# Sums of NF4 code steps in SBUF: five of seven by accumulating DMAs from GpSimd instead of VectorE adds

## The edit

The bounds are paired anew. Pairs 0 and 1 of each piece are summed by VectorE, as before; pairs 2 to 6, all with a remainder that is added and not subtracted, are added by DMAs from GpSimd's queue with an accumulating write, SBUF to SBUF, one for each half. The single bound and the first pair become one VectorE instruction, and the separate first step is gone: all values are in units of the single bound's step, and the block's maximum is multiplied by that step once (a small VectorE instruction). A DMA waits for its remainder and for the sum of the same half before it. The remainders get four buffers, the counts stay at three; a remainder's buffer is free when its add has ended or its DMA has landed. The one late piece in the tail keeps all its adds on VectorE.

```diff
--- before.py
+++ after.py
@@ -132,13 +132,14 @@
 PIECES = len(QBLOCKS)
 assert QBEGIN[-1] == DOWN_BLOCKS + (NF - 1) * TILE_BLOCKS
 SINGLE = 0
-PAIRS = ((1, 2, 6.638447284698486, 4.553654193878174), (3, 4, 9.517281532287598, 3.7328245639801025),
-         (5, 6, 10.824067115783691, 1.9927657842636108), (7, 9, -6.107574462890625, 1.7430212497711182),
-         (8, 10, -5.822126388549805, 2.200141191482544), (11, 12, -8.900681495666504, 4.965147018432617),
-         (13, 14, -4.57265043258667, 4.439239978790283))
+PAIRS = ((2, 3, 8.311455726623535, 4.323230266571045), (4, 6, 5.288699626922607, 1.7407680749893188),
+         (1, 14, -0.6792963743209839, 1.085199236869812), (5, 13, -1.2809038162231445, 1.3233482837677002),
+         (7, 9, -6.107574462890625, 1.7430212497711182), (8, 10, -5.822126388549805, 2.200141191482544),
+         (11, 12, -8.900681495666504, 4.965147018432617))
 HALVES = 2
 LEVELS = HALVES * len(PAIRS)
-RING = 3
+RING, COUNTS = 4, 3
+BY_VECTOR = 2
 
 QSTEPS = 13
 QFIRST = 5
@@ -154,34 +155,42 @@
 
 
 
-    def __init__(self, nc, stack, name, pieces, ring, w=None):
+    def __init__(self, nc, stack, name, pieces, ring, by_vector, w=None):
         def sb(n, s, d=F32):
             return stack.enter_context(nc.sbuf_tensor(f"{name}_{n}", s, d))
 
         def sem(n):
             return stack.enter_context(nc.semaphore(f"{name}_{n}"))
 
-        self.pieces, self.ring = pieces, ring
+        self.pieces, self.ring, self.by_vector = pieces, ring, by_vector
+        self.counts = min(ring, COUNTS)
         self.total = LEVELS * len(pieces)
         most, bufs = max(pieces), min(2, len(pieces))
         half = -(-most // HALVES) * BLK
         self.bufs = bufs
         self.w = w or sb("w", [P, bufs, most * BLK])
         self.acc = sb("acc", [P, bufs, most * BLK])
-        self.count = sb("count", [P, ring, half], mybir.dt.int8)
+        self.count = sb("count", [P, self.counts, half], mybir.dt.int8)
         self.left = sb("left", [P, ring, half])
-        self.max, self.safe, self.inv = sb("max", [P, bufs, most]), sb("safe", [P, most]), sb("inv", [P, most])
+        self.max, self.unit = sb("max", [P, most]), sb("unit", [P, bufs, most])
+        self.safe, self.inv = sb("safe", [P, most]), sb("inv", [P, most])
         self.ld, self.st = ([sem(f"{n}{i}") for i in range(bufs)] for n in ("ld", "st"))
-        self.seq, self.norm, self.first, self.done = (sem(n) for n in ("seq", "norm", "first", "done"))
+        self.seq, self.norm, self.done = (sem(n) for n in ("seq", "norm", "done"))
+        self.landed = [sem(f"landed{h}") for h in range(HALVES)]
         self.counted, self.left_ok, self.added = (sem(n) for n in ("counted", "left_ok", "added"))
         code = np.array(NF4, np.float32)
         self.bound = (code[:-1] + code[1:]) * np.float32(0.5)
         self.step = code[1:] - code[:-1]
-        self.both = [float(self.step[i] + self.step[j]) for i, j, _, _ in PAIRS]
-        self.larger = [float(max(self.step[i], self.step[j])) for i, j, _, _ in PAIRS]
+        one = float(self.step[SINGLE])
+        self.both = [float(self.step[i] + self.step[j]) / one for i, j, _, _ in PAIRS]
+        self.larger = [float(max(self.step[i], self.step[j])) / one for i, j, _, _ in PAIRS]
         for i, j, slope, _ in PAIRS:
             assert (self.step[i] >= self.step[j]) == (slope > 0)
-        self.base = float(np.float32(float(code[0]) + sum(b for b, p in zip(self.both, PAIRS) if p[2] > 0)))
+        self.one = one
+        self.base = float(code[0]) / one + sum(b for b, p in zip(self.both, PAIRS) if p[2] > 0)
+        assert all(slope < 0 for _, _, slope, _ in PAIRS[by_vector:])
 
     def cols(self, n):
         return self.pieces[n] * BLK
@@ -195,13 +204,29 @@
         at = -(-self.pieces[n] // HALVES) * BLK
         return t[:, n % self.bufs, 0:at] if h == 0 else t[:, n % self.bufs, at:self.cols(n)]
 
-    def slot(self, t, m):
+    def slot(self, t, m, ring):
         n, h = m // LEVELS, m % LEVELS % HALVES
         first = -(-self.pieces[n] // HALVES) * BLK
-        return t[:, m % self.ring, 0:first if h == 0 else self.cols(n) - first]
+        return t[:, m % ring, 0:first if h == 0 else self.cols(n) - first]
 
     def pair(self, m):
         return m % LEVELS // HALVES
+    def adds(self, m):
+        return m // LEVELS * HALVES * self.by_vector + min(m % LEVELS, HALVES * self.by_vector)
+    def landings(self, h, m):
+        n, rest = divmod(m, LEVELS)
+        return 16 * (n * (len(PAIRS) - self.by_vector) + max(0, (rest + 1 - h) // HALVES - self.by_vector))
+    def summed(self, eng, m):
+        if self.pair(m) < self.by_vector:
+            eng.wait_ge(self.added, self.adds(m + 1))
+        else:
+            eng.wait_ge(self.landed[m % HALVES], self.landings(m % HALVES, m + 1))
 
     def blocks(self, t, n):
         return self.whole(t, n).rearrange("p (b k) -> p b k", k=BLK)
@@ -218,55 +243,64 @@
 
     def scale(self, dve, n):
 
-        b, most = self.pieces[n], self.max[:, n % self.bufs, 0:self.pieces[n]]
+        b, unit = self.pieces[n], self.unit[:, n % self.bufs, 0:self.pieces[n]]
+        most = self.max[:, 0:b]
         dve.wait_ge(self.ld[n % self.bufs], 16 * (n // 2 + 1))
+        dve.tensor_reduce(most, self.blocks(self.w, n), AX_X, ALU.max, apply_absolute_value=True).then_inc(self.seq, 1)
+        dve.wait_ge(self.seq, 4 * n + 1)
+        dve.scalar_tensor_tensor(out=self.safe[:, 0:b], in0=most, scalar=0.0, in1=most, op0=ALU.is_equal, op1=ALU.add).then_inc(self.seq, 1)
         after(dve, self.done, n - 1)
-        dve.tensor_reduce(most, self.blocks(self.w, n), AX_X, ALU.max, apply_absolute_value=True).then_inc(self.seq, 1)
-        dve.wait_ge(self.seq, 3 * n + 1)
-        dve.scalar_tensor_tensor(out=self.safe[:, 0:b], in0=most, scalar=0.0, in1=most, op0=ALU.is_equal, op1=ALU.add).then_inc(self.seq, 1)
-        dve.wait_ge(self.seq, 3 * n + 2)
+        dve.tensor_scalar(unit, most, self.one, None, ALU.mult).then_inc(self.seq, 1)
+        dve.wait_ge(self.seq, 4 * n + 2)
         after(dve, self.norm, n)
         dve.reciprocal(self.inv[:, 0:b], self.safe[:, 0:b]).then_inc(self.seq, 1)
 
     def normalise(self, pool, n):
 
         piece = self.blocks(self.w, n)
-        pool.wait_ge(self.seq, 3 * (n + 1))
+        pool.wait_ge(self.seq, 4 * (n + 1))
         pool.tensor_tensor(piece, piece, self.per_block(self.inv, n), ALU.mult).then_inc(self.norm, 1)
-    def first_step(self, dve, n):
-        dve.wait_ge(self.norm, n + 1)
-        after(dve, self.st[n % self.bufs], 16 * (n // 2))
-        dve.tensor_scalar(self.whole(self.acc, n), self.whole(self.w, n), float(self.bound[SINGLE]), float(self.step[SINGLE]),
-                          ALU.is_gt, ALU.mult).then_inc(self.first, 1)
 
     def count_of(self, act, m):
 
         n, (_, _, slope, offset) = m // LEVELS, PAIRS[self.pair(m)]
         if m % LEVELS < HALVES:
             act.wait_ge(self.norm, n + 1)
-        after(act, self.left_ok, m - self.ring + 1)
-        act.activation(self.slot(self.count, m), self.half(self.w, m), ACT.Relu, bias=offset, scale=slope).then_inc(self.counted, 1)
+        after(act, self.left_ok, m - self.counts + 1)
+        act.activation(self.slot(self.count, m, self.counts), self.half(self.w, m), ACT.Relu, bias=offset, scale=slope).then_inc(self.counted, 1)
 
     def left_of(self, act, m):
 
         act.wait_ge(self.counted, m + 1)
-        after(act, self.added, m - self.ring + 1)
-        act.activation(self.slot(self.left, m), self.slot(self.count, m), ACT.Relu,
+        if m >= self.ring:
+            self.summed(act, m - self.ring)
+        act.activation(self.slot(self.left, m, self.ring), self.slot(self.count, m, self.counts), ACT.Relu,
                        bias=self.both[self.pair(m)], scale=-self.larger[self.pair(m)]).then_inc(self.left_ok, 1)
 
     def add(self, dve, m):
-        acc = self.half(self.acc, m)
-        dve.wait_ge(self.first, m // LEVELS + 1)
+        n, p, acc, left = m // LEVELS, self.pair(m), self.half(self.acc, m), self.slot(self.left, m, self.ring)
         dve.wait_ge(self.left_ok, m + 1)
-        after(dve, self.added, m - HALVES + 1)
-        dve.tensor_tensor(acc, acc, self.slot(self.left, m), ALU.subtract if PAIRS[self.pair(m)][2] > 0 else ALU.add).then_inc(self.added, 1)
+        if p == 0:
+            dve.wait_ge(self.norm, n + 1)
+            after(dve, self.st[n % self.bufs], 16 * (n // 2))
+            dve.scalar_tensor_tensor(out=acc, in0=self.half(self.w, m), scalar=float(self.bound[SINGLE]), in1=left,
+                                     op0=ALU.is_gt, op1=ALU.subtract).then_inc(self.added, 1)
+        elif p < self.by_vector:
+            dve.wait_ge(self.added, self.adds(m - HALVES + 1))
+            dve.tensor_tensor(acc, acc, left, ALU.subtract if PAIRS[p][2] > 0 else ALU.add).then_inc(self.added, 1)
+    def add_by_dma(self, pool, m):
+        if self.pair(m) >= self.by_vector:
+            pool.wait_ge(self.left_ok, m + 1)
```

(19 more changed lines are left out.)

## The program it belongs to

```python
x = L0_attn_hidden_states                       # (4, 512, 512) f32
xn = _layernorm(x, axis=-1)
s = _L0_attn_ref(xn, ...)                       # state-space mixer: 64 heads of 64, 8 groups, conv of 4 taps
g = _silu(_L0_ffn_ref(xn, w1, w2, w3))          # w1, w2, w3 (1376 x 512) go through NF4 first
x = x + s * g
xn = _layernorm(x, axis=-1)
s = _L1_attn_ref(xn, ...)
g = _silu(_L1_ffn_ref(xn, ...))                 # 16 experts, top 2
x = x + s * g

def nf4_quant_dequant(w):
    flat = w.reshape(-1, 64)
    absmax = jnp.max(jnp.abs(flat), axis=1, keepdims=True)
    normalized = flat / jnp.where(absmax == 0, 1.0, absmax)
    bounds = (NF4_CODE[:-1] + NF4_CODE[1:]) * 0.5
    idx = jnp.searchsorted(bounds, normalized)
    return (NF4_CODE[idx] * absmax).reshape(shape)
```

## Where the time went without the edit

| | us |
|---|---|
| median of 3 runs | 620.24 (619.01 to 623.9) |
| profiled execution | 622.1 |
| span of the profiled core (the slowest of 8; 614.0 to 620.3) | 620.3 |
| busy: PE, DVE, ACT, POOL | 503.4, 515.5, 360.8, 197.1 |
| mean granted TensorE clock, core 0 | 0.909 |

### Its profile

The page is one execution under the profiler, slowest core; times in us unless marked ns, Lnnn a source line. Parts: engine busy times, 40 slices in busy tenths (PEclk is TensorE's granted clock), DMA queues, the critical chain, the costliest instruction groups (busy, mean ns, idle before and its releaser), DMA issues. The chain is left out here.

```text
span 620.3 us, 6984 instructions; the slowest of 8 cores (614.0 to 620.3 us)
## 1 busy us (share of the span) xinstructions
PE 503.4 (81%) x2320; PEld 332.4 (54%) x2320; DVE 515.5 (83%) x642; ACT 360.8 (58%) x481; POOL 197.1 (32%) x120
## 2 busy tenths in 40 slices
PE   4856777879979998987979889877694859884996
PEld 4433335536635643653564465455372759873984
DVE  4548799999999999999999999999978545576543
ACT  2428678547457764866746756665673337973311
POOL 2200524531350432434153234026114050676100
PEclk9959899979889898999979979978696979997799
DMA  7905405714940951492392159034036598700000
GB/s 193 311 2 153 161 3 193 176 55 98 246 159 5 273 165 59 119 299 91 90 259 93 75 180 254 1 135 137 0 127 213 139 272 247 246 5 0 1 1 34
DMA packets 30866, 81.72 MB, mean 132 GB/s; under 512 B 4832, under 2 KB 10592, under 8 KB 29424
## 3 DMA queue, kind: packets, MB, share of 16 engines
q1 hardware_dynamic: 28672, 66.11, 36.2%
q10 hardware_dynamic: 2160, 15.17, 7.2%
HBM read 72.56 MB, written 8.72 MB: 131 GB/s over the span
## 5 line engine op out<-in xcount | busy, mean ns | idle before, releaser
L1123 PE MATMUL m_p_in<-m_xn,m_w 128*128 128x512 f32 (+2 forms) x640 | 242.4, 533 | 38.9 <-DVE m_cv L684 38.2
L1123 PEld LDWEIGHTS m_p_in<-m_xn,m_w 128*128 128x128 f32 x640 | 128.9, 208 | 130.4 <-issue 119.8
L263 DVE TENSOR_TENSOR q_acc<-q_acc,q_left 128x1024 f32<-128x1024 f32 (+2 forms) x112 | 173.7, 1555 | 10.5 <-ACT q_left L255 10.5
L255 ACT ACTIVATE q_left<-q_count 128x1024 f32<-128x1024 int8 (+2 forms) x112 | 113.2, 1021 | 38.9 <-DVE q_acc L263 37.4
L249 ACT ACTIVATE q_count<-q_w 128x1024 int8<-128x1024 f32 (+2 forms) x112 | 112.4, 1011 | 0.0
L684 DVE SCALAR_TENSOR_TENSOR m_cv<-m_p_in,m_cp,m_cv 128x511 f32<-128x511 f32 (+2 forms) x144 | 96.3, 693 | 5.2 <-ACT m_cv L944 4.9
L944 ACT ACTIVATE m_cv<-m_p_in,m_cp 128x512 f32<-128x512 f32 (+1 forms) x48 | 35.4, 738 | 73.3 <-PE m_p_in L1123 73.3
L602 POOL TENSOR_TENSOR m_exc<-m_exc,m_cv 128x1024 f32<-128x1024 f32 x16 | 42.7, 2671 | 85.5 <-ACT m_cv L952 85.5
L1123 PE MATMUL m_p_ou<-m_ow,m_y 128*128 128x512 f32 x128 | 60.9, 620 | 3.9 <-DVE m_y L785 3.0
L615 POOL TENSOR_TENSOR m_sq<-m_y 128x1024 f32<-128x1024 f32 x8 | 22.1, 2756 | 125.4 <-DVE m_y L769 125.4
L1123 PEld LDWEIGHTS m_p_ou<-m_ow,m_y 128*128 128x128 f32 x128 | 25.5, 202 | 33.1 <-issue 32.6
(11 more groups left out here) (182 smaller groups left out, 684.9 us busy)
## 6 DMA issues: line engine op xcount, KB each, us to landing
m_w<-in_w SPq DMA_DIRECT2D x40, 512.0 KB, 8.4
m_ow<-in_ow SPq DMA_DIRECT2D x16, 512.0 KB, 8.6
m_dab<-dat SPq DMA_DIRECT2D x16, 512.0 KB, 9.7
m_exc<-exc SPq DMA_DIRECT2D x16, 512.0 KB, 7.1
q_w<-in_w ACTq DMA_DIRECT2D x5, 1024.0 KB, 7.3
dq_rows<-q_acc ACTq DMA_DIRECT2D x5, 1024.0 KB, 3.9
k_raw<-dq_rows SPq DMA_DIRECT2D x20, 256.0 KB, 7.3
k_raw<-dq_down SPq DMA_DIRECT2D x10, 256.0 KB, 7.5
```

What stands on the lines that cost most here:

```text
L255: act.activation(self.slot(self.left, m), self.slot(self.count, m), ACT.Relu, bias=self.both[self.pair(m)], scale=-self.larger[self.pair(m ...
L263: dve.tensor_tensor(acc, acc, self.slot(self.left, m), ALU.subtract if PAIRS[self.pair(m)][2] > 0 else ALU.add).then_inc(self.added, 1)
L1123: last = pe.matmul(out, stat(k), mov(k), start=(k == 0), stop=(k == KD - 1))
```

## Measured

Slower: a run takes 2.5% more time than it did.

The kernel after took 635.38 us (median; 635.12 to 642.91) against 621.89 us for the kernel before in the same comparison: a ratio of 1.025, 95% interval 1.016 to 1.034. It is slower, by 1.6 to 3.4%. The profiled core's span is 633.3 us, against 620.3. In some executions the cores of a die show a lower granted clock and take some per cent longer; medians here are of all executions, and ratios leave such ones out.

What follows compares the result with a forecast made beforehand. The prediction took VectorE to bound the stretch from 80 to 460 us, with TensorE the bound after the change. From 620 us it took 25 for a free VectorE and added 3 for the last sums: 598 us, range 578 to 632.

Steps and rivals of the forecast that it cites:

- a free VectorE: Mixer, 80 to 460 us: TensorE's 52 us of idle time is the most it can return; 25 us booked.
- the last sums: Mixer's end: they now land by DMA before the final scaling, which adds 3 us.
- VectorE bounds the stretch from 80 to 460 us: VectorE is busy 373.2 of 380 us there, TensorE 328.0; input products wait 38.2 us for VectorE's taps.
- Some 139 us leave VectorE: Nearly all in the saturated stretch: 80 of 112 adds, about 125 us, and separate first steps, 14.3 us.
- An accumulating DMA lands in 4 to 7 us: Each half's chain of sums: a landing with its issue takes 4 to 7 us and just fits about 7.8 us.
- GpSimd has room: 80 to 460 us: GpSimd, busy 126.6 of 380 us, can issue the DMAs in order between its own products.
- The strongest way to the other side: Landings of about 10 us stretch eight pieces from 435 to 460 us, total near 640; slower by over 1%: 0.22.
- A fuller TensorE loses clock: Fuller TensorE ran at 0.92 of its clock on average, 0.70 beside the busiest DMA; may take some gain back.

## Looking back

### Why the prediction was wrong

**Main cause.** The change took most of VectorE's adds away and gave them to accumulating DMAs that are too slow for the place where they stand. One of 512 KB lands 8.0 us after its issue, and each waits for the one before it in the same half of the piece. With ScalarE's four remainder buffers and GpSimd's order tied to those landings (92.7 and 143.2 us of waits), the mixer's body ran at the old speed: 1260 matmuls from 80 to 420 us, 1258 before. At the end of the mixer, where no other work covers the chain, the last landings moved the start of the tail from 486.0 to 500.1 us. That is the slower 2.5%. Keeping only the last piece's adds on VectorE moved the start of the tail back to 485.6 us and the ratio to 0.983.

**It is the addition and its bytes.** With the same 80 DMAs of the same bytes written without adding, the landing was 4.3 us and the kernel took 577.9 us, 0.922 of before. The packets occupied the 16 DMA engines for 101 us where the adding ones took 211. With 256 KB added each time, the landing was 4.7 us and the ratio 0.937; with 64 KB, 2.7 us and 0.910. (These three kernels leave part of the sum out; their order of work is that of the change.) The number of issues and their cost on GpSimd were the same in the last two as in the change, so the issues are not what costs. Nor are the loads that land late: a weight load took 12.4 us in the change and 12.4 us with 256 KB added, where the kernel was 6% faster than before. The rest of the change alone, with no accumulating DMA, gave 0.989. With three of the seven pairs by DMA (ratio 0.969) the engines were as full as with plain writes (DMA share 0.78 and 0.77 from 80 to 420 us, 0.90 in the change), and the 512 KB landing was 7.8 us against 4.3, so the addition lengthens it at the same share. How much of the 8.0 us in the change comes from its fuller engines was not separated.

The Trainium skill ("DMA: Bandwidth & Descriptors", section "Anatomy of one DMA — SWDGE (gpsimd) path") fits a DMA from this queue as 2.0 us and the bytes over 436 GB/s, which gives an estimate of 3.2 us for 512 KB. The 80 plain writes here (448 to 512 KB), 2.8 us at the least and 4.1 at the median, lie around it; the accumulating ones, 4.3 us at the least and 8.0 at the median, all lie above. The same page says under "Rules for kernel authors" that an accumulate reads its destination and writes it later; the packet times above, twice those of a plain write, are in line with that.

**Step by step.** The prediction was 598 us, 578 to 632: 620, less 25 for a free VectorE, plus 3 for the last sums.

- *VectorE bounds the stretch from 80 to 460 us.* Right. With the landings short, the kernel became 6 to 9% faster. In the kernel before, the four cores at a granted clock of 0.95 to 0.97 ran no more matmuls from 80 to 420 us (1259 to 1279) than the four at 0.93 to 0.94 (1258 to 1278).
- *A free VectorE returns 52 us at most, TensorE's idle time, and 25 of them are booked.* In the change it returned nothing. The 25 had no working behind them, and the bound took TensorE's busy time as fixed: with 64 KB added each time the tail started 54.8 us earlier than before, and TensorE's busy time fell from 503.4 to 482.1 us.
- *Some 139 us leave VectorE.* Right in its own rows: adds of 173.7 and first steps of 14.3 us became 48.6 us of sums. VectorE's total fell by 114.6 us, since the other rows grew by some 25; the gated products, for one, from 474 to 760 ns in the mean, by a few of up to 3.3 us (the median stayed at 473).
- *An accumulating DMA lands in 4 to 7 us, and a half's chain has 7.8 us for each (two levels of 3.9 us), so it just fits.* This is the step that failed. The guess lay between a 1 MB plain store (3.9 us) and a queued load (8.4 us), as if adding cost no more than writing. The landing measured 8.0 us, and with the time until GpSimd issues the next one, the DMAs of one half stood 8.4 us apart at the median and 8.8 to 10.6 at the end of the last piece. No row of the kernel before held an addition. The sum of DMA work was not made either: a share of 0.44 plus 211 us of new packets in 440 us of mixer is over 0.9.
- *The last sums cost 3 us at the end.* Missed for the same reason: 14 us. The chain of the last piece ran at landing speed, and three things stood behind it in the engines' orders: the gate on ScalarE, the last output sum on VectorE, and the store of the piece.
- *GpSimd has room.* By busy time, yes (171 of 380 us). By order, no: the mixer's own sum of squares stood behind waiting issues, and TensorE waited 33.9 us for it, 4.9 before.
- *The strongest way to the other side: a landing of some 10 us stretches the eight pieces from 435 to 460 us, for 640 us in all.* Its cause, landings too slow for the chain, is what happened, at 8.0 us and 635; the prediction gave slower by over 1% a chance of 0.22. Its path is not: the last input product started at 466.8 us against 465.5, so the body did not stretch, and the loss came after it. That 640 lay so near is in part luck.
- *A fuller TensorE loses clock.* Not seen: with plain writes or 64 KB added, where it was fuller, the granted clock from 80 to 420 us was 0.96 to 0.98 on every core. The row that it was read from (315 to 330 us, clock 0.70) had TensorE 79% busy, less than the 86% of the whole stretch.

### What to carry to other kernels

Before work goes to a DMA, price the operation of that DMA, and not a plain copy of its size: here adding in SBUF doubled the packet time (2.64 us of all 16 engines against 1.26) and nearly the landing (8.0 us against 4.3). A serial chain of such DMAs must fit, with room for the traffic beside it, into the period of its consumer; here ScalarE and GpSimd, whose orders held waits on landings, waited with it. Let a fast engine do the last steps of the chain, where nothing hides a landing, and move as much as the landings allow, here probably three of seven pairs rather than five.

### What the runs showed of the hardware that was not expected

- The packets of accumulating SBUF-to-SBUF DMAs took 5.2 us of all 16 engines for a MB (211 us, 40.31 MB); plain ones of the same shape 2.5; the loads of the same run 3.3 (34.2% of 633.3 us, 66.11 MB).
- An accumulating issue held GpSimd for 927 ns in the mean, a plain one for 560, at 512 KB both.
- From 80 to 420 us the granted clock of TensorE was 0.93 to 0.94 on one die and 0.95 to 0.97 on the other in the kernel before, 0.91 to 0.94 on all cores after, and 0.96 to 0.98 on all with plain writes or 64 KB adds, although TensorE was busier there (311.8 of 340 us with plain writes, against 296.5 before). Of the 14% more matmuls on the slowest core, the shorter idle time (28 us against 43) covers only a part; the input products' mean of 512 ns against 533 is another. Why the clock was higher was not tried.
